# A graph layer with seven instead of five dense lookup tiles in each turn

## The edit

Nodes lie in groups of eight per lane, in 128 x 13 lanes. A dense tile takes 26 products of 512 columns (14 in the first half, 12 in the second). A turn has seven dense tiles: three for the dense chunk and four for one tile in each of four main chunks, so that 46 instead of 48 gathers are left in a turn. The fourteen half tiles are spread over all eleven places, with two in three of them. In the turns the sync engine loads the indices into a tile of its own; ScalarE no longer copies them, and a gather waits for its slot's earlier message instead.

```diff
-G = 7
-A1 = 14
-HALVES = [(0, 7), (7, 14)]
+G = 8
+A1 = 13
+HALVES = [(0, 7), (7, 13)]
 TURN = 2
-SPARE, SPARE2 = 1, 9
+TD = 7
+BURSTS = [[0], [1], [2], [3, 4], [5], [6], [7, 8], [9], [10], [11, 12], [13]]
+LAST_BURSTS = [[0], [1], [2], [3], [4], [5], [6], [7], [8], [9], []]
+LAST_PICKS = {3: 0, 4: 1, 6: 2, 8: 3, 10: 4}
+BANKS = [5, 6, 7, 5, 6, 7, 6]
+FAR_TARGETS = {0: (1, 2), 4: (1, 8), 5: (0, 0), 6: (0, 1)}
+SPARED = {d: (t, ahead) for t, (ahead, d) in FAR_TARGETS.items()}
...
+            def load_idx(s, half):
+                n = super_main(s, half * SLOTS)
+                sp.dma_start(turn_idx[:, half * SLOTS:(half + 1) * SLOTS, :].rearrange("p d t -> p (d t)"),
+                             src_t[:, bass.ds(n * T, SLOTS * T)]).then_inc(idx_landed[half], 16)
...
+            def turn_gather(s, d, tiles, landed):
+                if d % SLOTS == 0:
+                    pool.wait_ge(idx_landed[d // SLOTS], 16 * s + 16)
+                before = (s, place_of(d - SLOTS)) if d >= SLOTS else (s - 1, place_of(d + SLOTS))
+                pool.wait_ge(msg_ready, super_chunk(*before) + 1)
+                fetch(ring(MAIN0 + d), tiles, turn_idx[:, d, :], landed)
...
             def super_round(s, last=False):
                 for d in range(STEPS):
                     k = ring(MAIN0 + d)
-                    if d == SPARE:
-                        gather(super_main(s, d), k, T - 1, part_landed)
-                    elif d == SPARE2 and not last:
-                        gather(super_main(s, d), k, T - 1, part2_landed)
+                    if spared(d, last):
+                        turn_gather(s, d, T - 1, part_landed[d])
                     else:
-                        gather(super_main(s, d), k, T, rows_landed[k])
+                        turn_gather(s, d, T, rows_landed[k])
...
-                act.wait_ge(msg_ready, c + 1)
-                nc.scalar.copy(idx[:, k, :], src_all[:, bass.ds((n + SLOTS) * T, T)]).then_inc(idx_ready, 1)
+                if refill:
+                    act.wait_ge(msg_ready, c + 1)
+                    nc.scalar.copy(idx[:, k, :], src_first[:, bass.ds((n + SLOTS) * T, T)]).then_inc(idx_ready, 1)
...
-            def burst(b, d):
-                t, half = d // 2, d % 2
+            def burst(b, h):
+                t, half = h // 2, h % 2
...
                 if half == 0:
-                    wait_for(pe, picked_ready, b * T + (-2, -1, 1, 2, 0)[t])
+                    earlier = [u for u in range(t) if BANKS[u] == BANKS[t]]
+                    again = [u for u in range(TD) if BANKS[u] == BANKS[t]]
+                    wait_for(pe, picked_ready, b * TD + (earlier[-1] + 1 if earlier else again[-1] + 1 - TD))
...
-                    if d is not None:
-                        burst(s + 1, d)
+                    for h in (LAST_BURSTS if last else BURSTS)[p]:
+                        burst(s + 1, h)
                     windows(super_place(p), super_chunk(s, p), first, end)
...
+            def turn_picks(s, p, last=False):
+                if p == 0:
+                    pick(s, TD - 1, ring(MAIN0 + FAR_TARGETS[TD - 1][1]), T - 1)
+                elif last and p in LAST_PICKS:
+                    pick(s + 1, LAST_PICKS[p], SLOTS, LAST_PICKS[p])
+                elif not last:
+                    for t in [h // 2 for h in BURSTS[p - 1] if h % 2]:
+                        if t in FAR_TARGETS:
+                            pick(s + 1, t, ring(MAIN0 + FAR_TARGETS[t][1]), T - 1)
+                        else:
+                            pick(s + 1, t, SLOTS, t - 1)
+
+            def turn_hots(s, p, late, last=False, end=False):
+                now = (LAST_BURSTS if last else BURSTS)[p] if p >= 0 else []
+                if p == SUPER - 1:
+                    following = [] if end else [(s + 2, h) for h in BURSTS[0]]
+                else:
+                    following = [(s + 1, h) for h in (LAST_BURSTS if last else BURSTS)[p + 1]]
+                for b, h in following:
+                    if ((h - 2) % HB in now) == late:
+                        lane_one_hot(b, h)
...
                     one_hot(rel_c)
-                    if d is None:
-                        make_mask(s + 1)
-                    elif d < STEPS - 1:
-                        lane_one_hot(s + 1, d + 1)
-                    elif not last:
-                        lane_one_hot(s + 2, 0)
...
+                    turn_hots(s, p, False, last, last)
+                    turn_picks(s, p, last)
+                    if p == 1:
+                        make_mask(s + 1)
...
                     move(rel_c, first)
+                    turn_hots(s, p, True, last, last)
                     if last and p + 1 == SUPER:
-                        pick(s + 1, T - 1)
                         dense_argument(s + 1, FINAL, 0, far=False)
                     add_window(base, 0, first)
                     more_windows(rel_c, first, base, end)
```

More of the change, by code:

```diff
@@ L147, in gnn_layer @@
             raw_hT = early.enter_context(nc.sbuf_tensor("raw_hT", [P, (T + 1) // 2, P], F32))
-        HOT = A1 // 2 * P
-        lane_hot = [sb(f"lane_hot{s}", [P, HOT // P, P], F32R) for s in range(2)]
-        key = sb("key", [P, T * P], I32)
+        lane_hot = [sb(f"lane_hot{s}", [P, hi - lo, P], F32R) for s, (lo, hi) in enumerate(HALVES)]
+        key = sb("key", [P, TD * P], I32)
         picked = sb("picked", [P, G * H])
         EARLY = 2 * BJ * H + 2 * PAIRS * NP + (T + 1) // 2 * P
-        assert all(hi - lo == HOT // P for lo, hi in HALVES) and 2 * HOT + T * P + G * H <= EARLY
-        sb("spare_early", [P, EARLY - 2 * HOT - T * P - G * H])
+        assert A1 * P + TD * P + G * H >= EARLY
         sq = sb("sq", [P, FJ * H])
@@ L178, in gnn_layer @@
         ones = sb("ones", [1, P])
-        src_all = sb("src_all", [P, (MAINS + SLOTS) * T], I32)
-        side_all = sb("side_all", [P, SIDES * T], I32)
+        src_first = sb("src_first", [P, MAIN0 * T], I32)
+        side_all = sb("side_all", [P, RAW * T + DENSE * TD], I32)
         dst_all = sb("dst_all", [P, NT], I32)
@@ L184, in gnn_layer @@
         idx = sb("idx", [P, SLOTS, T], I32)
+        turn_idx = sb("turn_idx", [P, STEPS, T], I32)
         edge = sb("edge", [KE + 1, 2 * SLOTS + 1, P])
@@ L191, in gnn_layer @@
         lists_at = 2 * G * H
-        key_in = table_T[0:DENSE, lists_at:lists_at + T * P].bitcast(I32)
-        lists_at += T * P
+        key_in = table_T[0:DENSE, lists_at:lists_at + TD * P].bitcast(I32)
+        lists_at += TD * P
         far_in = table_T[0:S + 1, lists_at:lists_at + 2 * LIST].bitcast(I32)
@@ L219, in gnn_layer @@
         first_tab = sb("first_tab", [1, NCH + 1], I32)
-        digits = side_all[:, RAW * T:SIDES * T].bitcast(F32)
-        mask = sb("mask", [P, T, G])
+        digits = side_all[:, RAW * T:].bitcast(F32)
+        mask = sb("mask", [P, TD, G])
         parity = sb("parity", [P, P])
@@ L255, in gnn_layer @@
         ps_wagg = bank(1)
-        ps_dense = [bank(5), bank(6), bank(5), bank(6), bank(7)]
+        ps_dense = [bank(b) for b in BANKS]
         ps_upd = [bank(b, 2) for b in (0, 2, 5)]
@@ L262, in gnn_layer @@
         first_src_landed, raw_landed = sem("first_src_landed"), sem("raw_landed")
+        idx_landed = [sem(f"idx_landed{s}") for s in range(2)]
         table_stored, r_stored, q_stored = sem("table_stored"), sem("r_stored"), sem("q_stored")
@@ L277, in gnn_layer @@
         sp_list_landed, act_list_landed = sem("sp_list_landed"), sem("act_list_landed")
-        part_landed, part2_landed, parity_landed = sem("part_landed"), sem("part2_landed"), sem("parity_landed")
+        part_landed = {d: sem(f"part_landed{d}") for d in SPARED}
+        parity_landed = sem("parity_landed")
         far_landed, far_step, far_ready, far_stored = sem("far_landed"), sem("far_step"), sem("far_ready"), sem("far_stored")
@@ L364, in step_at, with place_of @@
             return None if p == TURN else p - (p > TURN)
+        def place_of(d):
+            return d + (d >= TURN)
         def super_place(p):
@@ L391, in gnn_layer, with turn_of, spared, full_before @@
         LAST_ROW = (N - 1) * 4 * H
-        KEY_PARTS = [(0, (T - 1) * P), ((T - 1) * P, T * P)]
+        KEY_PARTS = [(0, 4 * P), (4 * P, TD * P)]
+        HB = len([h for at in BURSTS for h in at])
+        LAST_HB = len([h for at in LAST_BURSTS for h in at])
+        PRE_TURN = PRE - SUPER
+        def turn_of(j):
+            return j - PRE_TURN
+        def spared(d, last):
+            return d in SPARED and not (last and SPARED[d][1])
+        PRE_SPARED = {MAIN0 - STEPS - 1 + place_of(d): d for d, (t, ahead) in SPARED.items() if ahead}
+        FULL0 = [len([n for n in range(MAIN0) if n % SLOTS == k and n not in PRE_SPARED]) for k in range(SLOTS)]
+        FULLS = [len([d for d in range(STEPS) if ring(MAIN0 + d) == k and d not in SPARED]) for k in range(SLOTS)]
+        def full_before(s, d, last):
+            k = ring(MAIN0 + d)
```

(190 more changed lines are left out.)

30 lines of the change are left out of this document (13 added, 17 removed).

## The program it belongs to

```python
h = jnp.maximum(_layernorm(x), 0.0)
msg = jnp.concatenate([h[src], edge_attr_16], axis=-1)
msg = jax.nn.gelu(msg @ W1 + b1)
msg = msg @ W2 + b2
agg = jax.ops.segment_sum(msg, dst, num_segments=12500)
y = jnp.concatenate([h, agg], axis=-1) @ W3 + b3
y = (y - mean(y)) * rsqrt(var(y) + 1e-6) * ln_scale + ln_bias
out = x + gelu(y) + h
```

## Baseline

| What | Before |
|---|---|
| Time, median of 3 | 3566.84 us |
| Profiled execution: time / span | 3564.47 us / 3562.7 us |
| TensorE busy | 2741.0 us (77%) |
| VectorE busy | 1744.8 us (49%) |
| ScalarE busy | 1708.7 us (48%) |
| GpSimd busy | 2640.2 us (74%) |
| Mean granted TensorE clock | 0.882 |

### One profiled run, no edit

The page is one execution under the profiler, slowest core; times in us unless marked ns, Lnnn a source line. Parts: engine busy times, 40 slices in busy tenths (PEclk is TensorE's granted clock), DMA queues, the critical chain, the costliest instruction groups (busy, mean ns, idle before and its releaser), DMA issues.

```text
span 3562.7 us, 88095 instructions
## 1 busy us (share of the span) xinstructions
PE 2741.0 (77%) x15345; PEld 2214.0 (62%) x15346; DVE 1744.8 (49%) x3766; ACT 1708.7 (48%) x7694; POOL 2640.2 (74%) x2795
## 2 busy tenths in 40 slices
PE   2556677878887878787888887878887887888786
PEld 2344466666666666666666666666666666666666
DVE  5532344545455445454545454455454545455455
ACT  3221245555555455555554545455545554545532
POOL 7777777777777777777777777777777777777771
PEclk8655699999899999999999999899999999989895
DMA  7233312121212121112121212112221122221113
GB/s 211 64 71 85 67 39 44 39 44 39 42 40 42 40 43 40 42 39 43 38 41 40 42 41 42 40 42 40 41 41 42 40 42 40 42 41 41 41 36 75
DMA packets 207472, 174.70 MB, mean 49 GB/s; under 512 B 79527, under 2 KB 149161, under 8 KB 207046
## 3 DMA queue, kind: packets, MB, share of 16 engines
q0 software_dynamic: 89360, 94.15, 14.7%
q1 hardware_dynamic: 116365, 79.82, 8.3%
q10 hardware_dynamic: 1702, 0.24, 0.0%
HBM read 157.71 MB, written 16.25 MB: 49 GB/s over the span
## 4 chain that ended last, share of the span: by engine, by line
POOL 54%; issue 22%; PE 6%; ACT 6%; ACTq 4%; DMA 3%; DVE 2%; DVEq 2%; POOLq 1%; SPq 0%
POOL rows L653 53%; ACT cols L742 4%; PE psum L1018 3%; DMA rows<-table,idx 3%; ACTq L377 2%; POOL table_T L642 2%; ACTq L738 1%; PE psum L1093 1%; ACT msg L778 1%; PE psum L988 1%; DVEq L1265 1%; ACTq L742 1%; ACT idx L781 1%; DVE rows L1223 0%; DVEq L1262 0%
## 5 line engine op out<-in xcount | busy, mean ns | idle before, releaser
L653 POOL DMA_INDIRECT rows<-table,idx x2720 | 2577.0, 947 | 829.4 <-issue 811.4
L1018 PE MATMUL psum<-lanes,lane_hot 128*128 128x448 f32 x7140 | 1764.9, 402 | 23.4 <-issue 23.1
L742 ACT ACTIVATE cols<-table_T,parity 128x1 f32 x6400 | 1235.9, 280 | 879.2 <-issue 879.2
L1018 PEld LDWEIGHTS psum<-lanes,lane_hot 128*128 128x128 f32 x7140 | 1445.2, 207 | 292.2 <-issue 110.6
L988 PE MATMUL psum<-hot,msg 128*65 128x64 f32 x6250 | 534.3, 237 | 595.0 <-DVE hot L1245 567.8
L988 PEld LDWEIGHTS psum<-hot,msg 128*65 128x65 f32 x6250 | 470.4, 149 | 803.8 <-DVE hot L1245 769.5
L1223 DVE TENSOR_TENSOR rows<-rows,psum 128x320 f32<-128x320 f32 x464 | 223.4, 481 | 798.3 <-DMA rows<-table,idx 789.0
L1245 DVE TENSOR_TENSOR hot<-dst_all,psum 128x320 f32<-128x320 f32 x625 | 304.8, 488 | 588.6 <-issue 588.5
L1305 DVE TENSOR_TENSOR lane_hot<-key,psum 128x896 fp32r<-128x896 int32 x510 | 550.8, 1080 | 0.0
L778 ACT ACTIVATE msg<-rows 128x320 f32<-128x320 f32 x564 | 262.4, 465 | 601.1 <-DVE rows L1223 558.0
L944 PE MATMUL psum<-w_edge,edge 81*128 81x320 f32 x1000 | 398.5, 481 | 31.2 <-issue 30.7
(11 more groups left out here) (140 smaller groups left out, 674.4 us busy)
## 6 DMA issues: line engine op xcount, KB each, us to landing
rows<-table SPq DMA_DIRECT2D x5600, 0.2 KB
rows<-table,idx POOLq DMA_INDIRECT x2720, 2.5
edge<-in_edge_t SPq DMA_DIRECT2D x100, 200.0 KB
key<-key_dram SPq DMA_DIRECT2D x51, 256.0 KB
rows<-table ACTq DMA_DIRECT2D x800, 0.2 KB
key<-key_dram SPq DMA_DIRECT2D x51, 64.0 KB, 3.3
parity<-parity_dram SPq DMA_DIRECT2D x100, 32.0 KB
table_T<-table SPq DMA_DIRECT2D x7, 448.0 KB, 4.4
```

The costliest lines, as they stand in the source:

```text
L653: nc.gpsimd.indirect_dma_start(out=rows[:, k, t * H:(t + 1) * H], out_offset=None, in_=table[0:N, :], in_offset=bass.IndirectOffsetOnAxis( ...
L742: one = nc.scalar.activation(cols[:, e:e + 1], table_T[:, bass.ds(node, 1)], ACT.Copy, scale=parity[:, e:e + 1])
L1018: last = nc.tensor.matmul(ps_dense[t][:, 0:G * H], lane_hot[half][:, a - lo, :], lanes[:, a, piece, :], start=(a == 0 and piece == 0), sto ...
```

## On the chip

New time over old: 1.0189, so slower.

The changed kernel took 3633.73 us (median of 4 runs, 3631.83 to 3636.91) against 3566.64 us before: ratio 1.0189, 95% interval 1.0171 to 1.0207. It is slower by 67 us; the prediction was 3505 us.

The account below looks back on a forecast made before the run. The prediction took TensorE as the new limit, 57.9 us a turn against GpSimd's 57.5; with 0.9 for waits a turn is about 58.8, 1.2 below 60.0, saving 60 us over 50 turns: 3505 us, range 3445 to 3610.

Parts of the forecast that it names:

- GpSimd's floor for 46 gathers: GpSimd's gathers in a steady turn: 46 at 1.25 us make 57.5 us, 2.5 us lower than with 48.
- a burst of 14 products: TensorE's products for a half tile: 3.09 us at 448 columns, scaled to 3.53 us at 512.
- most of its clock drops: TensorE's drops to a lower granted clock, today to 0.55: most should go once it hardly idles.
- the index copies that left ScalarE: Index copies on ScalarE, called off the path: they released only 2.1 us of GpSimd's idle time in five turns.
- TensorE's work: TensorE in a turn: 45.9 us of products, 10.3 for eleven times 0.94, and about 1.7: 57.9 us.
- the 1.7 us for the dense chunk and the loop's end: TensorE in a turn: the dense chunk's extra products and the loop's end, put at about 1.7 us.
- the limit passes to TensorE by its work alone: In a steady turn TensorE's 57.9 us, just above GpSimd's 57.5, makes TensorE the limit.
- the forecast saving of 60 us: Over 50 turns: each falls from 60.0 to about 58.8 us, 1.2 less, saving 60 us.
- VectorE's added work fits: VectorE in a turn: two more picks and four smaller one-hot builds fit, but couple more tightly with TensorE.
- 0.9 us a turn for waits: Allowance in each turn for waits from VectorE's tighter coupling with TensorE: 0.9 us.
- The rival that was named: TensorE waits behind longer vector work and falls to the lower clock: 62 us a turn, about 3665 us; slower given 0.21.

## Looking back

### Why the prediction was wrong

**The main cause.** In the changed kernel VectorE's code is loaded anew in every turn: five packets of 8 KB move, and the branch back to the loop's head takes a median of 3.78 us instead of 0.30. The change made VectorE's turn loop 18 instructions longer (353 to 371) and let it begin nine places later, and by the count of places its end then reached into a further 8 KB block of code, by one to seven instructions. By that count neither the 18 nor the nine alone would have carried it over; no run separates them. That the loop's place decides is shown by a pair of runs of the changed kernel with semaphore increments that VectorE runs once at its start, to shift the place of its loop: with 118 of them no block moved in the steady turns and the kernel took 3449.0 us; with 128, a whole block, the blocks moved and it took 3630.0 us. The 181 us between them are 3.8 us at each of 48 returns. Without the reload the change is worth 3.2% (ratio 0.9684 to the kernel before); with it, it costs 1.9% (1.0189).

**What held.** The prediction took GpSimd's floor for 46 gathers as 57.5 us. With the loop moved by 118 places the turn is 57.47 us and GpSimd waits for nothing longer than 0.3 us. It scaled a burst of 14 products by its columns to 3.53 us; such a burst takes 3.50 us (with the 118 increments, 1505.41 to the next sums at 1508.91). It expected a TensorE that hardly idles to lose most of its clock drops: with the loop moved the granted clock was 1.00 over 310 us, where the kernel before had 0.93. It called the index copies that left ScalarE off the path; no run tests that alone, but the moved loop's turn is GpSimd's floor without them, as the 60.0 us before were with them.

**The term that was mis-sized.** TensorE's work was put at 57.9 us a turn, just above GpSimd's floor. With the loop moved TensorE was busy 303.51 of 310 us at full clock, 56.3 us of a turn of 57.47. Two terms were somewhat large. The bursts were one: 26 products in a row took 6.29 us, where the scaling gives 6.56. The other was the 1.7 us for the dense chunk and the loop's end, for which no row had been shown: with the loop moved the sums, the dense chunk's products and the pause before the next burst take 2.0 us (1525.62 to 1527.63), 1.1 more than the usual 0.94. So the step that the limit passes to TensorE by its work alone did not hold: without the reload GpSimd stays the limit, and the forecast saving of 60 us would have been about half of the 112.7 us that were saved.

**The step that failed.** The prediction said that VectorE's added work fits, and allowed TensorE 0.9 us a turn for waits. The work does fit; but the sum held nothing for loading VectorE's code anew, a cost that no row of the kernel before showed. The 0.9 us is the term that failed. The reload cost TensorE a wait of 4.21 us in the turn that was looked at (such waits add up to 204.9 us from 400 to 3500 us), followed by a stretch at a granted clock of 0.53, where 12 products took 3.49 us (1546.01 to 1549.50) instead of 3.04 at full clock with the loop moved (1501.43 to 1504.47). From one dense chunk to the next that turn lasted 60.89 us (1544.54 to 1605.43).

**The rival that was named.** It foresaw TensorE waiting for one-hots and falling to the lower clock, with a turn of 62 us and 3665 us in all. The symptom was right and the size near (a median turn of 61.4 us, 3633.73 us in all), but the ground was not, so its nearness is in part luck: the same vector work in a moved loop took 3449.0 us. It was not longer vector work but a stop of VectorE's sequencer at the loop's return, with VectorE idle for 6.62 us against 2.67 us at a return of the moved loop.

**Why the cost is paid in full.** Moving the loop of the kernel before by 40 places brought the same reload, five blocks in every turn and a stop of 3.23 us, and changed nothing: 3561.54 us against 3561.74. There GpSimd is the limit and TensorE, busy 245.29 of 310 us, catches up. In the changed kernel TensorE has 56.3 us of work and GpSimd's floor is 57.5, so only 1.2 us of each turn can absorb anything: of the wait of 4.21 us and some 0.8 us of slow clock behind it (the sums, the dense chunk's products and the burst of 12 behind it took 5.86 us, 1543.64 to 1549.50, against 5.03 with the loop moved, 1008.64 to 1013.67), about 3.8 us are left, which agrees with the 3.8 us per return. This is an account by numbers of single turns, not a separate test. The change used up the slack that hides such a stop, and caused the stop as well.

**What was not the cause.** GpSimd's 36.6 us of waits for indices in 600 us of the changed kernel, some 3.7 us a turn, would nearly account for the turn by themselves (57.5 + 3.7 = 61.2, against a median of 61.4). They are an effect: with VectorE's loop moved and the index loads untouched, 1.2 us are left in 3000 us.

**What stays open.** That the loads begin when the loop reaches a fourth block fits all five kernels (none for three blocks, five a turn for four), but the blocks are counted, not seen, and how many blocks the memory holds, and why a loop that is smaller than four whole blocks (371 instructions of 512) is loaded anew, was not measured by itself. A VectorE loop made shorter instead of moved was not run.

### What to carry to other kernels

When an unrolled loop grows on an engine, look at the instruction queue in the list of DMA queues over the steady turns: packets there, and an idle time without a releaser at the loop's return, were here the sign that the code is loaded again in every turn. Whether it was depended on where the loop lies in its program: the loop of 353 instructions was loaded anew when moved by 40 places, and the one of 371 was not when moved by 118. Ten instructions ahead of the loop decided over 5% of the time, so try a loop moved before judging a change slow. And a wait that adds up almost exactly to the lost time (here GpSimd's for its indices) may still be an effect of another engine being late.

### What the runs showed of the hardware that was not expected

- A return to a loop's head on VectorE takes 0.30 to 0.33 us when no code is loaded, and a median of 3.2 to 3.8 us when it is; the loads come as 8 KB packets, five a turn for a loop of 353 or 371 instructions that, by the count of places, reaches into a fourth block.
- Ten instructions that run once ahead of the loop changed the time by 181 us (3449.0 against 3630.0).
- TensorE stayed at a granted clock of 1.00 over 310 us with 303.51 us busy (changed kernel, loop moved); in the kernel before, with and without its loop moved, it was busy for 245 and 249 us of 310 and the mean was 0.93.
